# Layer norm and e of a graph layer divided anew between ScalarE, VectorE and Pool, and panel 1 gathered in pieces

### What does this kernel compute?

```python
h = jnp.maximum(_layernorm(x, axis=-1), 0.0)
# in the layer, ego = h, split into 2048 users and 3072 items
u = par_u[0] * par_u[1] * (diag_u[:, None] * ego_u @ W_u) + ego_u
i = par_i[0] * par_i[1] * (diag_i[:, None] * ego_i @ W_i) + ego_i
e = jnp.concatenate([u, i], axis=0)
t = adj @ (adj.T @ e)
mu, var = jnp.mean(t, axis=-1, keepdims=True), jnp.var(t, axis=-1, keepdims=True)
out = (t - mu) * jax.lax.rsqrt(var + LN_EPS) * ln_gamma + ln_beta + h
x = x + out
```

### What does the change do?

- Moments: VectorE makes mean and variance as before; ScalarE makes h in one activation per row tile, relu(x * rs - mean * rs), with the scale and the bias per partition. VectorE makes the small bias `nb1`.
- e: one fused VectorE operation per row tile, (h W) * coef + h, in place of two operations per group.
- Buffers: h is kept for all tiles; the products have two banks, the transposed h two halves that lie in the last part of panel 1's buffer, so the last load of panel 1 waits for the last e.
- Groups: 6 instead of 7, prepared two ahead of the gather; the turns of panel 0 come later in VectorE's order.
- Pool's two sums for y wait until panel 1 is turned.
- The loads of par and of the items' coefficients are all issued at the start, by ScalarE's queue.
- Panel 1's gather and panel 0's scatter alternate on TensorE: groups 0 to 1, rounds 0 to 7, groups 2 to 4, rounds 8 to 11, groups 5 to 7, rounds 12 to 13, groups 8 to 9, rounds 14 to 19. VectorE makes its turn of the gathered panel 1 after nine of the ten groups instead of seven.

```diff
-PRE_GROUPS = [4, 4, 4, 4, 8, 8, 8]
+PRE_GROUPS = [4, 4, 8, 8, 8, 8]
...
-        h_sb = sb("h_sb", [P, 2, PRE_MAX, d])
-        hT1 = sb("hT1", [d, PRE_MAX, P])
-        st1 = sb("st1", [P, PRE_MAX, 6])
-        mv1 = sb("mv1", [P, PRE_MAX, 2])
-        sd1 = sb("sd1", [P, PRE_MAX])
-        rs1 = sb("rs1", [P, PRE_MAX])
+        h_sb = sb("h_sb", [P, tiles, d])
+        st1 = sb("st1", [P, tiles, 6])
+        mv1 = sb("mv1", [P, tiles, 2])
+        sd1 = sb("sd1", [P, tiles])
+        rs1 = sb("rs1", [P, tiles])
+        nb1 = sb("nb1", [P, tiles])
+        hT1 = nat[0:d, 1, tiles - GROUP:tiles, :].rearrange("p (b t) (u a) -> p b (t u) a", b=2, a=P)
...
-        e_ps = bank[7][:, :].rearrange("p (t c) -> p t c", c=d)
+        e_ps = [b[:, :].rearrange("p (t c) -> p t c", c=d) for b in bank[0:2]]
...
-        def hT1_bank(t):
-            return bank[4 + t // 4][0:d, t % 4 * P:(t % 4 + 1) * P]
+        def hT1_bank(g, t):
+            return bank[2 + 2 * (g % 2) + t // 4][0:d, t % 4 * P:(t % 4 + 1) * P]
...
             x_load(0)
+            x_load(1)
             for g in range(groups):
                 load(0, g)
-                if g + 1 < n_pre:
-                    x_load(g + 1)
+                if g + 2 < n_pre:
+                    x_load(g + 2)
             for g in range(groups):
+                if g == groups - 1:
+                    sp.wait_ge(e_ok, n_pre)
                 load(1, g)
...
-                size = PRE_GROUPS[g]
-                rows = x_sb[:, pre_at[g]:pre_at[g + 1], :]
-                pool.wait_ge(h_ok, g + 1)
-                nc.gpsimd.tensor_tensor(rows, rows, h_sb[:, g % 2, 0:size, :], ALU.add).then_inc(y_step, 1)
-                if g == 0:
-                    pool.wait_ge(ln_in, 32)
-                pool.wait_ge(y_step, 2 * g + 1)
-                nc.gpsimd.tensor_tensor(rows, rows, bet[:].unsqueeze(1).broadcast_to([P, size, d]),
+            pool.wait_ge(ln_in, 32)
+            pool.wait_ge(turned, 2 * groups)
+            for i, t in enumerate(range(0, tiles, LO)):
+                rows = x_sb[:, t:t + LO, :]
+                nc.gpsimd.tensor_tensor(rows, rows, h_sb[:, t:t + LO, :], ALU.add).then_inc(y_step, 1)
+                pool.wait_ge(y_step, 2 * i + 1)
...
+            act.dma_start(par[:, 0, :], par_u.partition_broadcast(P)).then_inc(par_in, 16)
+            act.dma_start(par[:, 1, :], par_i.partition_broadcast(P)).then_inc(par_in, 16)
+            act.dma_start(coef_i, diag_i.rearrange("(s p u) -> p s u", p=P, u=SUB)).then_inc(item_in, 16)
+            act.dma_start(wts[:, 1, :], w_i).then_inc(item_in, 16)
...
+            def pre_relu(g):
+                act.wait_ge(nb1_ok, g + 1)
+                for t in range(pre_at[g], pre_at[g + 1]):
+                    i = nc.scalar.activation(h_sb[:, t, :], x_sb[:, t, :], ACT.Relu, bias=nb1[:, t:t + 1],
+                                             scale=rs1[:, t:t + 1])
+                i.then_inc(h_ok, 1)
             def pre_copy(g):
                 act.wait_ge(hT1_done, g + 1)
+                if g >= 2:
+                    act.wait_ge(hw_done, g - 1)
                 for a in range(0, PRE_GROUPS[g], 4):
-                    i = nc.scalar.copy(hT1[:, a:a + 4, :],
-                                       bank[4 + a // 4][0:d, :].rearrange("p (t c) -> p t c", c=P))
+                    i = nc.scalar.copy(hT1[:, g % 2, a:a + 4, :],
+                                       bank[2 + 2 * (g % 2) + a // 4][0:d, :].rearrange("p (t c) -> p t c", c=P))
                 i.then_inc(hT1_ok, 1)
...
             pre_sd(0)
-            pre_copy(0)
-            pre_sd(1)
-            act.dma_start(coef_i, diag_i.rearrange("(s p u) -> p s u", p=P, u=SUB)).then_inc(item_in, 16)
-            act.dma_start(wts[:, 1, :], w_i).then_inc(item_in, 16)
-            pre_copy(1)
-            pre_sd(2)
-            for g in range(2, n_pre):
-                pre_copy(g)
-                if g + 1 < n_pre:
-                    pre_sd(g + 1)
+            pre_relu(0)
+            for g in range(1, n_pre):
+                pre_sd(g)
+                pre_copy(g - 1)
+                pre_relu(g)
+            pre_copy(n_pre - 1)
...
-            def pre_norm(g):
-                size = PRE_GROUPS[g]
-                rows = x_sb[:, pre_at[g]:pre_at[g + 1], :]
-                h = h_sb[:, g % 2, 0:size, :]
+            def pre_stats(g):
                 dve.wait_ge(x_in[g], 16)
-                for t in range(size):
-                    step(nc.vector.bn_stats(st1[:, t, :], rows[:, t, :]))
+                for t in range(pre_at[g], pre_at[g + 1]):
+                    step(nc.vector.bn_stats(st1[:, t, :], x_sb[:, t, :]))
                 dve.wait_ge(step1, steps[0])
-                for t in range(size):
-                    step(nc.vector.bn_aggr(mv1[:, t, :], st1[:, t, :]))
-                if g >= 2:
-                    dve.wait_ge(y_step, 2 * (g - 2) + 1)
+                for t in range(pre_at[g], pre_at[g + 1]):
+                    i = nc.vector.bn_aggr(mv1[:, t, :], st1[:, t, :])
+                i.then_inc(var1_ok, 1)
+            def pre_scale(g):
+                at = slice(pre_at[g], pre_at[g + 1])
+                dve.wait_ge(sd1_ok, g + 1)
+                step(nc.vector.reciprocal(rs1[:, at], sd1[:, at]))
                 dve.wait_ge(step1, steps[0])
-                nc.vector.tensor_tensor(h, rows, mv1[:, 0:size, 0:1].broadcast_to([P, size, d]),
-                                        ALU.subtract).then_inc(var1_ok, 1)
-                dve.wait_ge(sd1_ok, g + 1)
-                step(nc.vector.reciprocal(rs1[:, 0:size], sd1[:, 0:size]))
-                dve.wait_ge(var1_ok, g + 1)
-                dve.wait_ge(step1, steps[0])
-                nc.vector.scalar_tensor_tensor(
-                    out=h, in0=h, scalar=0.0, in1=rs1[:, 0:size].unsqueeze(2).broadcast_to([P, size, d]),
-                    op0=ALU.max, op1=ALU.mult).then_inc(h_ok, 1)
+                nc.vector.scalar_tensor_tensor(out=nb1[:, at], in0=mv1[:, at, 0], scalar=-1.0, in1=rs1[:, at],
+                                               op0=ALU.mult, op1=ALU.mult).then_inc(nb1_ok, 1)
+            def pre_coef(side, came, a, b):
+                dve.wait_ge(came, 16 * 2)
+                nc.vector.tensor_scalar(coef[:, a:b], coef[:, a:b], parp[:, side:side + 1], None,
+                                        ALU.mult).then_inc(coef_ok, 1)
...
             def pre_e(g):
-                size = PRE_GROUPS[g]
-                e = e_sb[:, pre_at[g]:pre_at[g + 1], :]
+                dve.wait_ge(coef_ok, 1 if pre_at[g] < user_tiles else 2)
                 dve.wait_ge(h_ok, g + 1)
                 dve.wait_ge(hw_done, g + 1)
-                c = coef[:, pre_at[g]:pre_at[g + 1]].unsqueeze(2).broadcast_to([P, size, d])
-                step(nc.vector.tensor_tensor(e, e_ps[:, 0:size, :], c, ALU.mult))
-                dve.wait_ge(step1, steps[0])
-                nc.vector.tensor_tensor(e, e, h_sb[:, g % 2, 0:size, :], ALU.add).then_inc(e_ok, 1)
+                for t in range(pre_at[g], pre_at[g + 1]):
+                    i = nc.vector.scalar_tensor_tensor(out=e_sb[:, t, :], in0=e_ps[g % 2][:, t - pre_at[g], :],
+                                                       scalar=coef[:, t:t + 1], in1=h_sb[:, t, :],
+                                                       op0=ALU.mult, op1=ALU.add)
+                i.then_inc(e_ok, 1)
...
+            pre_stats(0)
+            pre_stats(1)
+            pre_scale(0)
+            pre_stats(2)
+            pre_scale(1)
             dve.wait_ge(par_in, 16 * 2)
             nc.vector.tensor_tensor(parp[:], par[:, :, 0], par[:, :, 1], ALU.mult).then_inc(parp_ok, 1)
-            dve.wait_ge(user_in, 16 * 2)
             dve.wait_ge(parp_ok, 1)
-            nc.vector.tensor_scalar(coef[:, 0:user_tiles], coef[:, 0:user_tiles], parp[:, 0:1], None,
-                                    ALU.mult).then_inc(coef_ok, 1)
-            dve.wait_ge(coef_ok, 1)
+            pre_coef(0, user_in, 0, user_tiles)
+            pre_coef(1, item_in, user_tiles, tiles)
             pre_e(0)
-            for g in range(1, n_pre):
-                pre_norm(g)
-                if pre_at[g] == user_tiles:
-                    dve.wait_ge(item_in, 16 * 2)
-                    nc.vector.tensor_scalar(coef[:, user_tiles:tiles], coef[:, user_tiles:tiles], parp[:, 1:2],
-                                            None, ALU.mult).then_inc(coef_ok, 1)
-                    dve.wait_ge(coef_ok, 2)
-                if g >= 2:
-                    pre_e(g - 1)
-                    turn_pre(g - 2)
-            pre_e(n_pre - 1)
-            turn_pre(n_pre - 2)
+            done = 0
+            for g in range(3, n_pre + 2):
+                if g < n_pre:
+                    pre_stats(g)
+                if g - 1 < n_pre:
+                    pre_scale(g - 1)
+                pre_e(g - 2)
+                if g >= 4:
+                    turn(0, done)
+                    done += 1
```

(112 more changed lines are left out.)

### What does the profiler show before the change?

The page is one execution under the profiler, slowest core; times in us unless marked ns, Lnnn a source line. Parts: engine busy times, 40 slices in busy tenths (PEclk is TensorE's granted clock), DMA queues, the critical chain, the costliest instruction groups (busy, mean ns, idle before and its releaser), DMA issues.

```text
span 430.5 us, 11988 instructions
## 1 busy us (share of the span) xinstructions
PE 390.1 (91%) x5640; PEld 273.6 (64%) x5640; DVE 268.3 (62%) x255; ACT 79.6 (18%) x192; POOL 18.5 (4%) x27
## 2 busy tenths in 40 slices
PE   2768999999999989999999999999899999999940
PEld 2445766687567647766766766776586577667730
DVE  2889999902970775199079349609825961990166
ACT  2112141500050005005002300500320050050130
POOL 4324200000000000000000000000000000000000
PEclk9896999999999999999999999999999999999995
DMA  7999990079929956993993897599299659900012
GB/s 211 365 381 387 387 356 0 3 240 376 360 89 313 390 195 215 392 367 119 336 387 146 296 390 293 197 322 390 88 340 386 239 200 379 386 18 3 2 50 73
DMA packets 57201, 108.37 MB, mean 252 GB/s; under 512 B 3360, under 2 KB 5920, under 8 KB 57152
## 3 DMA queue, kind: packets, MB, share of 16 engines
q1 hardware_dynamic: 55552, 107.49, 69.3%
q10 hardware_dynamic: 1472, 0.05, 0.2%
q0 software_dynamic: 128, 0.07, 0.2%
HBM read 106.29 MB, written 1.31 MB: 250 GB/s over the span
## 4 chain that ended last, share of the span: by engine, by line
PE 38%; DMA 27%; SPq 21%; DVE 10%; issue 2%; ACT 2%; DVEq 0%; ACTq 0%
DMA nat<-in_adj 27%; PE bank L439 22%; SPq L169 21%; PE bank L432 10%; PE bank L446 3%; DVE nat L333 2%; DVE e_sb L328 1%; PE bank L423 1%; DVE st L302 1%; DVE e_sb L326 1%; DVE h_sb L309 1%; DVE nat L388 1%; DVE nat L383 1%; DVE nat L393 1%; DVE mv L305 1%
## 5 line engine op out<-in xcount | busy, mean ns | idle before, releaser
L333 DVE STREAM_TRANSPOSE nat<-nat 128x2048 f32<-128x2048 f32 x100 | 221.7, 2276 | 111.6 <-PE bank L432 111.6
L432 PE MATMUL bank<-nat,e_sb 128*64 128x256 f32 x1600 | 185.2, 390 | 10.8 <-DMA nat<-in_adj 6.7
L439 PE MATMUL bank<-nat,g_rep 32*64 32x512 f32 x2560 | 178.9, 589 | 0.6
L432 PEld LDWEIGHTS bank<-nat,e_sb 128*64 128x64 f32 x1600 | 114.4, 140 | 78.6 <-DMA nat<-in_adj 13.7
L439 PEld LDWEIGHTS bank<-nat,g_rep 32*64 32x64 f32 x2560 | 111.2, 132 | 34.3 <-issue 6.5
L256 ACT COPY g_rep<-g_turn 32x256 f32<-32x256 f32 x160 | 64.4, 402 | 274.2 <-DVE g_turn L339 270.5
L446 PE MATMUL bank<-nat,g_rep 32*64 32x256 f32 x1280 | 83.6, 380 | 0.0
L446 PEld LDWEIGHTS bank<-nat,g_rep 32*64 32x64 f32 x1280 | 59.2, 131 | 8.7 <-issue 0.5
L379 DVE TENSOR_REDUCE ssq<-nat 128x8 f32<-128x512 f32 x5 | 3.4, 682 | 21.8 <-ACT nat L270 21.8
L410 PE MATMUL bank<-ident,h_sb 128*64 128x128 f32 x40 | 6.5, 304 | 10.8 <-DVE h_sb L316 10.8
L423 PEld LDWEIGHTS bank<-wts,hT 64*128 64x128 f32 x80 | 10.2, 201 | 4.5 <-issue 4.5
(11 more groups left out here) (33 smaller groups left out, 45.5 us busy)
## 6 DMA issues: line engine op xcount, KB each, us to landing
nat<-in_adj SPq DMA_DIRECT2D x100, 1024.0 KB, 13.0
result<-nat SPq DMA_DIRECT2D x5, 256.0 KB, 2.1
x_sb<-in_x SPq DMA_DIRECT2D x3, 256.0 KB, 11.7
x_sb<-in_x SPq DMA_DIRECT2D x4, 128.0 KB, 9.0
gam<-in_L_gnn_ln_gamma POOLq DMA_DIRECT2D x1, 32.0 KB, 6.1
bet<-in_L_gnn_ln_beta POOLq DMA_DIRECT2D x1, 32.0 KB, 7.1
coef<-in_L_gnn_diag_u ACTq DMA_DIRECT2D x1, 8.0 KB, 2.3
wts<-in_L_gnn_W_u ACTq DMA_DIRECT2D x1, 16.0 KB, 4.6
```

The costliest lines, as they stand in the source:

```text
L333: nc.vector.transpose(a, a).then_inc(turned, 1)
L432: i = nc.tensor.matmul(acc1[k % 2][half(c), :], e_sb[:, t, :], nat[:, k % 2, t, WH * c:WH * (c + 1)], start=(t == 0), stop=(t == tiles - 1))
L439: return nc.tensor.matmul(h_main[q][half(c), :], g_rep[quad(q), k % 2, i, :], a, start=(k == 0 and i == 0), stop=(k == last and i == BLOCK ...
```

### How long did it take before?

| | before |
|---|---|
| median of 3 runs | 432.18 us (431.0 to 432.58) |
| the profiled execution | 432.4 us, its span 430.5 us |
| TensorE busy | 390.1 us, 91% of the span |
| VectorE, ScalarE, Pool busy | 268.3, 79.6, 18.5 us |
| granted TensorE clock, mean of the span | 0.974 |
| HBM over the span | 250 GB/s (up to about 388 GB/s in a stretch) |
| VectorE in the preparation: L309, L316, L326, L328 | 4.2 + 3.8 + 3.7 + 6.0 = 17.7 us |
| VectorE in the preparation: moments, L302 and L305 | 5.5 + 3.4 us |
| the end of the first scatter (`nat` of panel 0 free) | 93.7 us |

### What was predicted before the run?

The prediction took TensorE to bound the kernel, with the changed part setting when the panel loop starts. Of 13.4 us idle and slow clock about 7.5 would return: 432.2 - 7.5 = 424.7 us, range 419.5 to 430.0.

### Faster or slower?

Run time went up by 3.2%.

The kernel became slower: 446.0 us against 432.4 us (medians of four runs each), a ratio of 1.032 (95% interval 1.028 to 1.035). In the profiled execution the span went from 430.5 to 444.7 us.

A forecast was written before the change was run, and what follows sets the result against it.

The forecast's parts named there:

- panel 1's gather covers the turns that VectorE finishes late: Ahead of the first scatter: panel 1's gather was to cover VectorE's late turns of panel 0; no size given.
- the sum: Whole kernel: of 13.4 us idle and slow clock about 7.5 come back, 432.2 - 7.5 = 424.7 us.
- 7.5 us of idle time and slow clock come back: TensorE's start: about 7.5 of 13.4 us regained, no more because the new start is slower.
- 13.4 us of idle time and slow clock: TensorE in the stretch to 52.6 us: 9.4 us idle and about 4 us from a granted clock of 0.89.
- the estimate was 8: VectorE's e: 40 fused operations at 0.20 us each, about 8 us, against 17.7 us in the table.
- all those waits down to VectorE's amount of work: TensorE's idle time to 52.6 us, 9.4 us, put down to VectorE doing layer norm, e and turns in sequence.
- the first gather some 2 us later than before: Start: TensorE's first gather waits for the transposes of group 2, some 2 us later than in the kernel before.
- The rival that was named: Preparation: ScalarE becomes the serial stage, TensorE waits longer for h, 438 us; slower was given 0.10.
- The end of the first scatter sets the end of the kernel: Loop over panels: whatever the end of the first scatter (93.7 us) gains, the end of the kernel gains.
- from 52.6 us on TensorE is never idle: Kernel before, after the preparation: TensorE was claimed to have no idle time from 52.6 us on.

### Why was the prediction wrong?

The prediction said 424.7 us (419.5 to 430.0), faster; measured were 446.0 us, against 432.4 before. Point by point:

**The main cause.** The first scatter needs all ten turns of panel 0, and the change let TensorE reach it after only two groups of panel 1's gather, while VectorE had seven of the ten turns still to do when it began the last e. TensorE stood idle for 8.3 us and ran the matmuls behind the wait slowly. With the gather of panel 1 put back ahead of the scatter, and the new preparation kept, the kernel took 432.3 us, a ratio of 1.0004 (0.997 to 1.004) to the kernel before: undoing that order takes the whole loss away. With the alternation kept but seven groups gathered first it took 433.5 us, so it is not the alternation that costs but the early place of the scatter. The same early place put into the kernel before, whose turns come sooner, cost only 2.7 us (434.8 us). With the two groups kept and four turns moved into VectorE's idle time it took 439.2 us and the wait was 2.4 us, so the lateness of the turns comes from VectorE's order.

**The step that failed first: "panel 1's gather covers the turns that VectorE finishes late".** The prediction gave this no number. Two groups cover some 3.7 us of TensorE; from the end of panel 0's gather, near 60.5 us, to the first scatter at 72.5 us some 12 us had to be covered. The turns could have been set out in the same way as the rest: seven at 2.2 us behind the last e are 15.4 us, and the place of each turn and each e in VectorE's order stood in the diff. The turn of the gathered panel 0 (g) stands behind nine of them, at 68.5 us, and ScalarE's copies of g behind that ended the wait. In its timeline VectorE takes its work in order, so an e that waits for TensorE holds back turns that are ready: VectorE was idle for 8.2 us ahead of the fifth e and for 2.7 us ahead of the sixth, and four turns put into that time ran there.

**The clock behind a wait was no term of the sum.** In the 6.3 us after the 8.3 us of idle time the granted clock was 0.59, most of it at the lower level of 1.2 GHz, and 64 matmuls of the scatter took 6.20 us; in the run that gathered seven groups first, where TensorE had not been idle ahead of them, they took 3.69 us. So the wait cost 2.5 us beside its own length. This is not the same for every wait: behind one of 2.4 us, in the run with four turns sooner, the same matmuls took 3.69 us, and behind one of 2.0 us, in the kernel before with the early scatter alone, 5.39 us; why was not followed. The Trainium skill, "TensorE: Matmul & The Clock Gate", Part 1, tells of a gate with these two levels that follows how busy the engine has been; the trace agrees, with 0.59 behind the wait of 8.3 us and 1.00 in the same stretch with panel 1 gathered whole.

**The step that failed second: "7.5 us of idle time and slow clock come back".** The 7.5 was a share of 13.4 us of idle time and slow clock for which the prediction gave no working. On balance none came back: with only the scatter's place undone, the new preparation was as quick as the old. There TensorE was idle for 19.8 us up to the end of the first scatter (16.3 before), and its busy time was 75.2 us (77.4 before): what the clock gave, the waits took. VectorE's work did shrink as reckoned (the 40 fused operations took 8.2 us, the estimate was 8), but VectorE had not been what TensorE lacked most. Now it waits instead, 18.0 us for products of TensorE and 7.2 us for x, and TensorE's waits for h grew from 10.8 to 18.6 us while its 3.9 us for e vanished. The prediction had put all those waits down to VectorE's amount of work; as the timelines read, what sets them is a round of short dependent steps over three engines, and the change lengthened it by one (ScalarE's relu) and put other work between its steps. No run took the relu back, so this reading is not shown.

**Mis-sized: the start.** The prediction put the first gather some 2 us later than before (12.2 us); it began at 23.9 us. TensorE's timelines, before and after, at the first gather:

```profile
12.21 3.60 PE L432 MATMUL bank<-nat,e_sb 128*64 128x256 f32 x16 [1.57 <-DVE e_sb L328]
...
22.05 1.92 PE L420 MATMUL bank<-ident,h_sb 128*64 128x128 f32 x8 [2.44 <-ACT h_sb L240]
23.89 3.17 PE L442 MATMUL bank<-nat,e_sb 128*64 128x256 f32 x16
```

The first e was done at 17.2 us, but the gather stands behind the transposes of the third group, whose h came at 22.0 us. Ahead of that two loads were late: the third part of x, issued behind 1 MB of adj, landed at 12.3 us, and the last of ScalarE's six early loads landed 12.3 us after its issue, at 16.2 us, and VectorE waited for both in order, ahead of work whose data were there. With the third part of x issued earlier and the items' coefficients used only where needed, the change took 442.6 us, 3.5 us less; together with the gather put back whole it took 430.4 us, a ratio of 0.9958 (0.993 to 0.999). So the idea of the preparation was good for 0.4% here, not for the 1.7% that the sum gave it.

**The rival that was named is not what cost the time.** It had ScalarE as the serial stage, perhaps with table loads between root and relu, at 438 us. TensorE did wait longer for h, as it said, but with panel 1 gathered whole ScalarE still made h, TensorE still waited 18.3 us for it, and the kernel took 432.3 us. There is one table load of 1,283 ns in the whole preparation, and roots and relus follow each other without another. The Trainium skill, "ScalarE: Activation LUTs", says in "Table sets: the hidden batching unit" that cheap functions such as relu are in every table set, and in "What ACT_TABLE_LOAD costs" that the load itself takes about 1,283 ns; the trace agrees, with one load of 1,283 ns and none between root and relu. A relu of 128x64 took 429 ns, eight in a row 2.76 us; but ScalarE itself was idle for 9.1 us waiting for VectorE's `nb1`, so the pace was not ScalarE's alone.

**What held.** The end of the first scatter sets the end of the kernel: it came 14.1 us later (107.85 us against 93.7), and the span grew by 14.2 us. In the eight traces of this case that point lies between 92.5 and 107.9 us, and from it to the end of the span it is 334.5 to 336.9 us. Only "from 52.6 us on TensorE is never idle" ends with that point: between 110 and 120 us of the kernel before it was busy for 8.97 of 10 us.

Open: the wait of 4.0 us for the fifth group's h, which no run removed. In VectorE's timeline that group's `nb1` stands behind an e that waits 6.5 us and behind a turn, but that this is its cause was not tried.

### What carries over to other kernels?

When work is moved behind a point that another engine must reach first, count what that engine still has to do there (operations times their duration, in its own order) against the work that is to cover it; here some 12 us were needed and two groups gave 3.7. Fewer busy microseconds on an engine are worth nothing while its in-order queue waits: place the operations that are ready ahead of the one that waits. A wait of the matrix engine can cost more than its length: here 2.5 us of slow clock stood behind 8.3 us of waiting, and none behind a wait of 2.4 us.

### What did the runs show of the hardware?

Small loads issued one behind the other, beside large ones, landed later and later. ScalarE issued six at the start of the kernel after (up to 30 us: KB each, us from issue to landing); the second, of 16 KB, took 2.4 us and the sixth, of 16 KB too, 12.3 us:

```profile
wts<-in_L_gnn_W_u ACTq DMA_DIRECT2D x1, 16.0 KB, 2.4
par<-in_L_gnn_par_u ACTq DMA_DIRECT2D x1, 1.0 KB, 6.5
...
wts<-in_L_gnn_W_i ACTq DMA_DIRECT2D x1, 16.0 KB, 12.3
```

Whether their place behind one another or the large loads beside them set this was not tried. Issuing the six also kept ScalarE for 5.2 us, from 0.7 to 6.0 us (0.47 to 2.05 us each). Its table load and first root came only then, at 6.0 us (4.4 before), and TensorE had its first h at 9.7 us instead of 6.9.
